# One kernel, three edits: links of 96 by 96 columns, one barrier at each border of stages, and the feed forward stage's roots among the gathers

## What was changed

`close_semaphores` no longer has a barrier: a stage's semaphores are cleared on GpSimd behind the block's own barrier and released one stage later, and every stage has semaphores of its own names. The links product takes rows 0 to 95 of one operand and columns 32 to 127 of the other, the part that is copied out. In the combine and feed forward stage the root of group g - 1 stands behind five of the eight gathers of group g, each group is normalised directly behind its statistics, the residual sums of all groups come first, and the last bias is added by VectorE to the residual and no longer by a product with a row of ones. In the routing stage ScalarE's wait for the weights stands behind its first roots.

```diff
--- before.py
+++ after.py
@@ -24,17 +24,25 @@
     pass
 
 
+OPENED = []
+
+
 def open_semaphores(nc, names):
-    return {n: nc.alloc_semaphore(n) for n in names.split()}
+
+    OPENED.append(names)
+    return {n: nc.alloc_semaphore("%s_%d" % (n, len(OPENED))) for n in names.split()}
+
+
+RETIRED = []
 
 
 def close_semaphores(nc, sems):
 
+    while RETIRED:
+        nc.release_semaphore(RETIRED.pop())
     for s in sems.values():
         nc.gpsimd.sem_clear(s)
-    nc.all_engine_barrier()
-    for s in sems.values():
-        nc.release_semaphore(s)
+        RETIRED.append(s)
 
 
 def normalise_stats(nc, dve, psum, stats, moments, var_eps, s, count):
@@ -541,7 +549,8 @@
 
     FF = 512
     FC = FF // P
-    s = open_semaphores(nc, NORM_SEMS + "first_done second_done w_in extra_done both_done up_mm up_done down_mm down_done")
+    ROOT_AFTER = 5
+    s = open_semaphores(nc, NORM_SEMS + "first_done second_done w_in extra_done bias_done both_done up_mm up_done down_mm down_done")
     with ExitStack() as mem:
         def sb(name, shape, dt=FP32):
             return mem.enter_context(nc.sbuf_tensor("f1_" + name, shape, dt))
@@ -550,7 +559,7 @@
         w1 = sb("w1", [P, FF])
         b1 = sb("b1", [P, FC])
         w2 = sb("w2", [P, FC, D])
-        b2 = sb("b2", [1, D])
+        b2 = sb("b2", [P, D])
         n = norm_buffers(sb, "n")
         xT = sb("xT", [P, GROUPS, GT])
         up = sb("up", [P, 2, FC, GT])
@@ -576,9 +585,10 @@
                     nc.gpsimd.tensor_tensor(n["rstd"][:, g, :], n["var"][:, g, :], m.neg_half[:, 0:GS], ALU.pow).then_inc(s["ln_rstd"], 1)
 
                 for g in range(GROUPS):
-                    gather_group(nc, ys, io["slots1_y"], x["slots"], g, m.gathered1)
+                    gather_group(nc, ys, io["slots1_y"], x["slots"], g, m.gathered1, range(0, ROOT_AFTER))
                     if g > 0:
                         root(g - 1)
+                    gather_group(nc, ys, io["slots1_y"], x["slots"], g, m.gathered1, range(ROOT_AFTER, 2 * GS))
                 root(GROUPS - 1)
 
             @block.scalar
@@ -599,6 +609,11 @@
 
                     nc.vector.tensor_tensor(m.h[:, seqs(g), :], m.h[:, seqs(g), :], x1[:, seqs(g), :], ALU.add).then_inc(s["extra_done"], 1)
                     dve.wait_ge(s["extra_done"], g + 1)
+                    nc.vector.tensor_tensor(m.h[:, seqs(g), :], m.h[:, seqs(g), :], b2[:, :].unsqueeze(1).to_broadcast([P, GS, D]),
+                                            ALU.add).then_inc(s["bias_done"], 1)
+
+                def mixture(g):
+                    dve.wait_ge(s["bias_done"], g + 1)
                     nc.vector.tensor_tensor(m.h[:, seqs(g), :], m.h[:, seqs(g), :], moe[:, seqs(g), :], ALU.add).then_inc(s["both_done"], 1)
 
                 def finish(g):
@@ -613,17 +628,17 @@
                                                        n["rstd"][:, g, j:j + 1], ALU.subtract, ALU.mult)
                     last.then_inc(s["xh_done"], 1)
 
+                dve.wait_ge(s["w_in"], 96)
+                for g in range(GROUPS):
+                    residual(g)
                 for g in range(GROUPS):
                     combine_group(nc, dve, ys, x["weights"], moe, s, g, m.gathered1)
                     dve.wait_ge(s["second_done"], g + 1)
                     normalise_stats(nc, dve, moe[:, seqs(g), :], n["stats"][:, g], n["mom"][:, g], n["var"][:, g, :], s, g + 1)
-                    residual(g)
+                    mixture(g)
+                    normed(g)
                     if g > 0:
-                        normed(g - 1)
-                    if g > 1:
-                        finish(g - 2)
-                normed(GROUPS - 1)
-                finish(GROUPS - 2)
+                        finish(g - 1)
                 finish(GROUPS - 1)
                 dve.wait_ge(s["down_done"], GROUPS)
 
@@ -647,9 +662,7 @@
                     for c in range(FC):
                         pe.wait_ge(s["up_done"], FC * g + c + 1)
                         for j in range(GS):
-                            if c == 0:
-                                nc.tensor.matmul(down_ps[g % 2][:, j, :], m.ones_row[0:1, 0:P], b2[:, :], start=(j == 0), stop=False, skip_group_check=True)
-                            last = nc.tensor.matmul(down_ps[g % 2][:, j, :], up[:, g % 2, c, j * P:(j + 1) * P], w2[:, c, :], start=False,
+                            last = nc.tensor.matmul(down_ps[g % 2][:, j, :], up[:, g % 2, c, j * P:(j + 1) * P], w2[:, c, :], start=(c == 0 and j == 0),
                                                     stop=(c == FC - 1), skip_group_check=True)
                     last.then_inc(s["down_mm"], 1)
     close_semaphores(nc, s)
@@ -1089,7 +1102,7 @@
                     if half == 0:
                         pe.wait_ge(xt_in[j % SLOTS], 16 * NB * (j // SLOTS + 1))
                     for h in range(HH * half, HH * (half + 1)):
-                        last = nc.tensor.matmul(BT4[:, h % HH, :], A[:, j % LAG, h, :], XT[:, j % SLOTS, h, :], start=True, stop=True)
+                        last = nc.tensor.matmul(BT4[0:P - BLK, h % HH, BLK:P], A[:, j % LAG, h, 0:P - BLK], XT[:, j % SLOTS, h, BLK:P], start=True, stop=True)
                     last.then_inc(s["bt_mm"], 1)
 
                 def right_side(j):
@@ -1981,12 +1994,12 @@
                                          oob_is_err=False).then_inc(scattered, 16)
 
 
-def gather_group(nc, ys, buffer, slots, g, gathered):
-
-    for k in range(2):
-        for b in range(GS * g, GS * (g + 1)):
-            nc.gpsimd.indirect_dma_start(out=ys[:, k, b, :], out_offset=None, in_=buffer,
-                                         in_offset=bass.IndirectOffsetOnAxis(ap=slots[:, k, b:b + 1], axis=0)).then_inc(gathered[g], 16)
+def gather_group(nc, ys, buffer, slots, g, gathered, part=range(2 * GS)):
+
+    for i in part:
+        k, b = i // GS, GS * g + i % GS
+        nc.gpsimd.indirect_dma_start(out=ys[:, k, b, :], out_offset=None, in_=buffer,
+                                     in_offset=bass.IndirectOffsetOnAxis(ap=slots[:, k, b:b + 1], axis=0)).then_inc(gathered[g], 16)
 
 
 def combine_group(nc, dve, ys, weights, dst, s, g, gathered):
@@ -2128,11 +2141,11 @@
 
                 nc.scalar.preload_act_table_set("natural_log_exp_and_others")
                 act.wait_ge(s["consts"], 1)
-                act.wait_ge(s["w_in"], 192)
                 root1(0)
                 root2(0)
                 root1(1)
                 normal(0)
+                act.wait_ge(s["w_in"], 192)
                 turned(0)
                 root1(2)
                 root2(1)
@@ -3092,6 +3105,8 @@
 
 
 def program(nc, io):
+    RETIRED.clear()
+    OPENED.clear()
     with ExitStack() as mem:
         m = Model()
         m.psum = mem.enter_context(nc.psum_tensor("psum", [P, 8, 512], FP32))
@@ -3189,8 +3204,8 @@
     for n in ("router_w", "ew1", "eb2", "sw1", "ff_w1"):
         o["L0_ffn_" + n] = i["L0_ffn_" + n]
     o["L0_ffn_router_b4"] = np.tile(i["L0_ffn_router_b"].reshape(1, -1), (1, GS))
-    for n in ("sb2", "ff_b2"):
-        o["L0_ffn_" + n] = i["L0_ffn_" + n].reshape(1, -1)
+    o["L0_ffn_sb2"] = i["L0_ffn_sb2"].reshape(1, -1)
+    o["L0_ffn_ff_b2"] = np.broadcast_to(i["L0_ffn_ff_b2"], (P, D))
     for n in ("sw2", "ff_w2"):
         o["L0_ffn_" + n] = rows(i["L0_ffn_" + n])
     o["L0_ffn_eb1"] = i["L0_ffn_eb1"].reshape(16, 4, P).transpose(0, 2, 1)
```

## The computation

```python
def step(W, inp):                      # delta rule, 128 steps, 8 heads of 64
    qt, kt, vt, bt = inp
    wk = jnp.einsum('bhde,bhe->bhd', W, kt)
    v_new = bt * (vt - wk)
    W = W + jnp.einsum('bhd,bhe->bhde', v_new, kt)
    return (W, jnp.einsum('bhde,bhe->bhd', W, qt))
...
moe_out = mix + shared                 # first mixture, top 2 of 16 experts
fh = layer_norm(moe_out, ff_ln_g, ff_ln_b)
ff_out = jax.nn.silu(fh @ ff_w1 + ff_b1) @ ff_w2 + ff_b2
return x + moe_out + ff_out
```

## Baseline

| what | before |
|---|---|
| time, median of 3 (lowest to highest) | 2329.05 us (2328.53 to 2331.55) |
| the profiled execution's own time, and its span | 2324.72 us, 2323.0 us |
| busy share of the span: PE, DVE, ACT, POOL | 79%, 64%, 47%, 48% |
| mean granted clock of TensorE | 0.878 of full speed |
| 295 to 500 us (delta rule): PE busy, granted clock | 197.54 of 205 us, 1.00 |
| 500 to 514 us (about one turn of it): PE, DVE, ACT, POOL busy | 13.55, 10.83, 8.67, 12.30 us |
| 984 to 1011 us (feed forward): PE busy, granted clock | 0.00 us, 0.50 |
| 1011 to 1024, 1024 to 1039, 1039 to 1053: granted clock | 0.74, 0.77, 1.00 |
| border behind the feed forward stage: last add's end, next stage's first transfer | 1065.03, 1066.88 us |

### Its profile

One profiled execution on the slowest core, in us unless ns is written; L12 is line 12 of the kernel. 1 busy time (PEld: TensorE's weight loads), 2 busy tenths in 40 slices (PEclk: granted clock), 3 DMA queues, 4 the chain that ended last, 5 costly groups with the idle time before them and its releaser, 6 DMA issues. The chain is left out here.

```text
span 2323.0 us, 39789 instructions
## 1 busy us (share of the span) xinstructions
PE 1845.1 (79%) x13994; PEld 1183.3 (51%) x13994; DVE 1483.8 (64%) x2794; ACT 1080.8 (47%) x2732; POOL 1122.2 (48%) x1094
## 2 busy tenths in 40 slices
PE   6996799999975759846477776799984999964990
PEld 4553477777764449723122232466641666642550
DVE  3667777777523312144799968799966799954552
ACT  2672256666643214313666647455546455541110
POOL 3100756565550400050199961699921799923005
PEclk9997799999986569968699998799996799986995
DMA  8000111111210027410032210222201222201662
GB/s 297 1 1 7 43 31 37 34 35 29 50 38 8 32 88 224 139 36 17 11 91 82 80 38 2 62 85 77 75 6 17 61 77 75 69 20 60 197 183 66
DMA packets 196410, 149.85 MB, mean 65 GB/s; under 512 B 93378, under 2 KB 155545, under 8 KB 194696
## 3 DMA queue, kind: packets, MB, share of 16 engines
q1 hardware_dynamic: 191624, 138.68, 21.0%
q0 software_dynamic: 4608, 8.86, 1.3%
HBM read 108.86 MB, written 39.19 MB: 64 GB/s over the span
## 5 line engine op out<-in xcount | busy, mean ns | idle before, releaser
L1672 POOL TENSOR_TENSOR mc_hc<-mc_states,mc_c_sb 128x1024 f32<-128x1024 f32 x192 | 451.5, 2351 | 52.6 <-DVE mc_states L1765 35.5
L1765 DVE TENSOR_TENSOR_SCAN mc_states<-psum,mc_dbu 128x512 f32<-128x512 f32 x384 | 459.9, 1217 | 11.6 <-ACT psum L1683 5.3
L1803 PE MATMUL psum<-mc_hc,ident 128*128 128x512 f32 x768 | 426.0, 651 | 48.4 <-POOL mc_hc L1672 45.7
L1683 ACT ACTIVATE psum<-dt,a 128x508 f32<-128x508 f32 x384 | 261.3, 686 | 17.8 <-DVE mc_states L1765 16.6
L802 POOL TENSOR_TENSOR fw_tmp<-zeros 128x30 f32<-128x30 f32 (+14 forms) x240 | 124.8, 520 | 199.6 <-DMA zeros<-fw_blocks 181.4
L1662 POOL TENSOR_TENSOR mc_dbu<-dtu,mc_b_sb 128x384 f32<-128x384 f32 x192 | 191.5, 998 | 13.6 <-ACT mc_b_sb L1690 13.6
L1803 PEld LDWEIGHTS psum<-mc_hc,ident 128*128 128x128 f32 x768 | 124.0, 195 | 107.7 <-POOL mc_hc L1672 66.9
L840 ACT ACTIVATE fw_U<-psum 32x128 f32<-32x128 f32 x440 | 117.8, 268 | 97.0 <-PE psum L1101 48.8
L1751 DVE TENSOR_TENSOR mc_dbu<-psum,dtu 128x640 f32<-128x640 f32 x192 | 154.0, 802 | 9.1 <-PE psum L1783 8.9
L1690 ACT ACTIVATE mc_b_sb<-psum 128x192 f32<-128x192 f32 x192 | 63.4, 330 | 172.9 <-PE psum L1789 172.3
L806 POOL TENSOR_TENSOR zeros<-zeros,fw_tmp 128x30 f32<-128x30 f32 (+14 forms) x240 | 134.5, 560 | 18.8
(11 more groups left out here) (440 smaller groups left out, 4194.1 us busy)
## 6 DMA issues: line engine op xcount, KB each, us to landing
mc_c_sb<-c_rows SPq DMA_DIRECT2D x192, 256.0 KB, 3.2
e_w<-in_L_ffn_ew SPq DMA_DIRECT2D x64, 256.0 KB, 3.0
slots_x<-zeros SPq DMA_DIRECT2D x12, 1024.0 KB, 12.6
e_x<-slots_x SPq DMA_DIRECT2D x96, 128.0 KB, 2.3
slots_y<-e_y SPq DMA_DIRECT2D x96, 128.0 KB, 2.0
e_w<-in_L_ffn_w SPq DMA_DIRECT2D x64, 128.0 KB, 2.2
fw_blocks<-fw_A SPq DMA_DIRECT2D x128, 32.0 KB, 1.7
zeros<-fw_blocks SPq DMA_DIRECT2D x8, 512.0 KB, 3.6
```

The lines of the kernel that those rows point to most:

```text
L1672: nc.gpsimd.tensor_tensor(hc[:, k % 2], states[:, k % 2], c_sb[:, k % AHEAD, :].unsqueeze(1).to_broadcast([P, HALVES, GT]), ALU.mult).then ...
L1683: nc.scalar.activation(decay4[:, f, :, 1:P], z["dt"][:, f, cols].rearrange("p (b t) -> p b t", b=GS)[:, :, 1:P], ACT.Exp, scale=z["a"][:, ...
L1765: nc.vector.tensor_tensor_scan(out=states[:, k % 2, f, :], data0=decay_ps[:, f, :], data1=dbu[:, k % 2, f, :], initial=0.0, op0=ALU.mult, ...
L1803: last = nc.tensor.matmul(y_ps[:, f, :], m.ident, hc[:, k % 2, f, :], start=(n == 0), stop=(n == NSTATE - 1), skip_group_check=True)
```

## Forecast, written ahead of the run

Three edits act in different places, each with its own limit: borders with the moved wait 27, feed forward stage 18, links 9, together 54 us, so 2329 - 54 = 2275 us, range 2258 to 2298.

## Measured

Faster: a run takes 2.7% less time than it did.

| what | before | after |
|---|---|---|
| ratio of the times | | 0.9727, 95% interval 0.9682 to 0.9772 |
| so, from 2329.05 us | | 2265.5 us (2255.0 to 2275.9), 63.6 us less |
| the profiled execution's time, and its span | 2324.72, 2323.0 us | 2273.49, 2271.7 us |
| busy share: PE, DVE, ACT, POOL | 79%, 64%, 47%, 48% | 80%, 66%, 48%, 49% |
| mean granted clock of TensorE | 0.878 | 0.884 |

Some executions run at a lower clock and take longer; the ratios leave them out, the plain median of ten of the changed kernel, 2302.44 us, does not, and the profiles of two experiments (combine stage alone, 2413 us, and one head, 2361 us) are of such executions. Stage times are differences of rows of the timeline. Each is the distance from a stage's first row to the end of its last work.

The account below looks back on a forecast made before the run.

Parts of the forecast that it names:

- Borders and the moved wait: At stage borders, clears run beside the next stage's start: 25 us, and 2 from the routing stage's later weight wait, 27 together.
- the allowance for stages that soon need GpSimd: Taken off the borders' 38 us: two gathering stages left out, half at the delta rule stage, something off three scans; leaves 25.
- The moved wait: Routing stage: ScalarE sat 5.04 us for the weights; moving that wait gives back about 2 us beyond the border's gain.
- Combine and feed forward stage: TensorE begins 9 us earlier, a group without bias products saves 2 to 3 us, later gathers take some back: 18 us.
- The forecast wait of the last group for its gathers: Combine and feed forward stage: the last group waits for the later gathers, which takes back some gain; no separate size given.
- Links: Delta rule stage: a quarter fewer columns give 0.5 us per turn, 16 us in 32 turns, of which 9 us remain.
- the step that half of these passes' time would come off the stage: Delta rule stage: TensorE is 97% busy, but half the gaps move into waits for ScalarE, so 9 of 16 us count.
- The way to the other side: Delta rule stage: denser work lowers the clock from 1.00 to 0.8 over 430 us, costing some 90; slower was given 0.02.

Follow-up runs that it names:

- one head: The kernel before with the links product of only the first of four heads in each half, from the second item on; ratio 0.9978 (0.9943 to 1.0013).

## Looking back

### Why the prediction was right, and where its terms were off

The change made the kernel 63.6 us faster (ratio 0.9727), and the main cause is the borders: with the single barrier and the moved wait alone it took 0.9848 of the time, 35.4 us less. The edits of the combine and feed forward stage alone gave 17.9 us (0.9923), the smaller links alone 6.8 us (0.9971). The three make 60.1 us, inside the whole's interval (53 to 74 us), so no large interplay shows. The forecast was 54 us less, 27 from the borders with the moved wait, 18 and 9, and so 2275 us.

- **Borders and the moved wait, forecast 27, measured 35.4 (28.6 to 42.2).** The reading was right that a clear costs some 0.08 us, that a border's length goes with the number of clears, and that the clears can run beside the next stage unless it needs GpSimd. The idle time at the borders fell by 37.7 us in the traces. The mis-sized term is the allowance for stages that soon need GpSimd. Of 38 us for all clears, 3.5 were taken off for the two stages that begin with gathers, about 2 for the delta rule stage and, as 25 was left, some 7.5 for the three scans. The three scans together pay 1.2 us, because ScalarE's 1.28 us table load and first decays keep VectorE from its first scan nearly as long as the late GpSimd does (3.96 us into the first, 3.63 before). The combine stage's border shrank by 1.8 us and its first gather comes 1.9 us later, so leaving that out was right. The delta rule stage gave back not 2 but all 3.7, as TensorE's first pass moved from 3.78 to 7.46 us into the stage. With the awaited constant set in the setup stage that pass comes at 2.5 us, which shows that the clears ahead of the constant, and the fill that they push back, cause it. The closing route stage, for which nothing was taken off, gave back about 2 (three traces at 90.6 to 90.9 us against four at 88.4 to 89.5). So the traces leave some 37.7 - 1.2 (scans) - 1.9 - 3.7 - 2 = 28.9 us where 25 was forecast; with the moved wait's 1.5 that is 30.4, inside the interval of the measured 35.4.
- **The moved wait, forecast 2 of the 27, measured 1.5.** The routing stage takes 109.36 us against 110.84. ScalarE's wait of 5.04 us for the weights is gone, but a wait of 3.52 us for two constants of GpSimd, which come behind the 60 clears, stands in its place. It is the delta rule stage's wait for a constant again, which the forecast did not have here.
- **Combine and feed forward stage, forecast 18, measured 17.9 (11.2 to 24.7).** TensorE was forecast to start 9 us sooner and did so by 8.4 with this stage's edits alone; with all edits it is 6.8 us, as GpSimd's first gather then comes behind 22 clears inside the stage (2.6 us into it, not 0.7). A group without bias products was forecast to save 2 to 3 us; it takes 8.6 us, not 11.0. The forecast wait of the last group for its gathers did not come: its passes follow the third group's without a gap. What was not forecast is a standstill of 8.9 us between the first two groups in the changed kernel's profile (3.5 us before, 3 us in another place with this stage's edits alone). The stage took 71.05 us with all edits and 66.65 with its own alone; unchanged it took 81.9 us, and 83.9 to 85.7 in three other traces. That 18 and 17.9 meet so closely is luck, as the interval and these parts show.
- **Links, forecast 9, measured 6.8 (2.1 to 11.4) by time, some 3 by trace.** The passes shrank as forecast, eight from 1.06 to 0.84 us, some 14 us of TensorE's busy time in the stage's 32 turns. But the step that half of these passes' time would come off the stage failed in the full turns, those in which new items enter: 21 turns took 314.3 us, as before (314.0, in a scatter of some 2), and the 3.8 us that went came out of the end of the stage, where none enter. With three of four heads left out of the links product in the kernel before, 24 us of TensorE's busy time went out of 315 us, and the 21 turns still took 314.0 us: TensorE waited for ScalarE's and VectorE's results instead. A busy share of 97% did not make TensorE the limit.
- **The way to the other side,** a lower clock in the delta rule stage that would have ended near 2365 us, did not come: the granted clock stayed at 0.98 to 1.00 from 298 to 603 us, and behind that, to the stage's end, it was 0.86 as before.

What stays open is which chain of waits holds the full turns at 15.5 us; the runs only show that it is not TensorE's passes for the links.

### What to carry to other kernels

Count what a stage border costs from two borders of different size, and let the cleaning up run beside the next stage; then look at each next stage's first wait for the engine that cleans, and set what it waits for before the border: in three stages here ScalarE waited 1.3 to 3.5 us for a small constant behind the clears. Behind a table load or a first transfer such a delay may cost nothing. And a busy share of 97% is a guess at a limit until some work is taken out: in a software pipeline such passes can fill waits that are there anyway.

### What the runs showed of the hardware

- **A large fill on GpSimd slows VectorE's normalisation.** The same VectorE operation from 128x128 to 128x128 took 2.87 us beside GpSimd's 3.51 us fill in the changed kernel, 1.61 us beside the last 1.5 us of that fill in the kernel before, and 0.35 us where the constant was set ahead and the fill came after it. So 1.3 us (2.87 - 1.61) of the 3.7 that the delta rule stage gave back are this, and 2.4 are the later start of the operation, 4.44 us into the stage in place of 2.02. The Trainium skill ("SBUF — State Buffer", section "SBUF: two separate sides") states that GpSimd and some VectorE operations lock a shared pair of ports for a whole instruction. The trace agrees: the operation ends at 184.85 and the fill at 184.77, before at 182.08 and 182.00.
- **TensorE's results can be taken late beside a row of gathers.** In the changed kernel VectorE waited 9.57 us for TensorE's product, which is shown as done at 1002.83, and went on at 1012.55, just behind the last gather of its group (issued 1010.76 to 1011.71). With the constant set ahead it is the same place and 9.6 us long, and it ends 2.5 us behind the last gather (1005.38 to 1007.84); with the stage's edits alone it is another place and 3 us; in the kernel before the product is done at 1025.59 and taken at 1029.08. The token stage shows such a wait in every trace, as here in the changed kernel:

```profile
16.68 0.63 PE L519 MATMUL psum<-t_wo,t_bv_rows 16*128 16x128 f32 x2
...
23.35 0.94 POOL L205 DMA_INDIRECT t_emb<-in_L_tok_E,t_idx  x1 [0.30 <-issue]
...
24.90 0.29 DVE L379 TENSOR_REDUCE t_wff_mean<-psum 128x1 f32<-128x128 f32 x1 [10.56 <-remote]
```

  There it ends at 24.2 to 25.9 us in four traces, around the end of GpSimd's row of gathers (24.3 to 24.7), but at 20.6, 21.7 and 22.4 us in the other three, with two or three gathers still to come. So the end of the gathers is not always what ends it. At other times in the same rows of gathers TensorE's results were taken at once (at 993.24, 0.1 us after the pass that ended at 993.14). What starts the wait and what ends it was not tested.
